# Weight sums on ScalarE, a normalisation on GpSimd, a residual added by TensorE in a routed transformer block

### What does this kernel compute?

```python
def _bit_quant(W):
    scale = jnp.clip(jnp.mean(jnp.abs(W), axis=-1, keepdims=True), 1e-05, None)
    return jnp.clip(jnp.round(W / scale), -1.0, 1.0) * scale

x = x + attention(_layernorm(x), ctx, ctx, Wq, bq, ..., Wo, bo)   # softmax over the 64 tokens, 16 heads
h = _layernorm(x) * ln_gamma + ln_beta
shared = silu(h @ _bit_quant(shared_w1).T) @ _bit_quant(shared_w2).T
probs = softmax(h @ router_w.T)
e = argmax(probs)                        # one expert for a token
routed = max(probs) * (silu(h @ _bit_quant(expert_w1[e]).T) @ _bit_quant(expert_w2[e]).T)
out = x + shared + routed
```

### What does the change do?

ScalarE makes |w| in three pieces and takes their sums along as it goes; VectorE only compares with the scales and multiplies by the signs; ScalarE then multiplies the second layer's signs by their scale. The last weight block moves from behind the chunks into round 15, and all blocks are loaded and prepared earlier. TensorE adds the residual into the output projection as an identity matmul, and ScalarE copies the sum to the rows. The second normalisation and its variance term move from VectorE to GpSimd; in the last round but one GpSimd makes the residual before the running count.

```diff
-        LATER = {2 * e + 1: e for e in range(1, BLOCKS - 1)}
+        LATER = {2 * e - 1: e for e in range(1, BLOCKS)}
 # SyncE
-                if k in (2, 4, 6, 8, 10, 12):
-                    load_ffn_weights(1 + k // 2)
-                if k == 13:
-                    load_ffn_weights(BLOCKS - 1)
+                if k % 2 == 0 and k < 2 * BLOCKS - 4:
+                    load_ffn_weights(2 + k // 2)
 # GpSimd
             def scale2(c, k):
+                pool.wait_ge(st2_chain, c * 4 + 4)
+                nc.gpsimd.tensor_scalar(w2var[:, :], mv2[:, :, 1], 1.0 + LN_EPS, LN_EPS * LN_EPS, ALU.mult, ALU.add).then_inc(stats2_done, 1)
                 pool.wait_ge(stats2_done, c + 1)
                 if k >= 1:
                     pool.wait_ge(n2_done, c * 2)
                 nc.gpsimd.tensor_tensor(rstd2[:, :], w2var[:, :], minus_half[:, :], ALU.pow).then_inc(rstd2_done, 1)
+            def normalise2(c, r):
+                pool.wait_ge(rstd2_done, c + 1)
+                for i in range(2):
+                    nc.gpsimd.tensor_scalar(rows[:, r, i, 0:D], rows[:, r, i, D:2 * D], mv2[:, i, 0:1], rstd2[:, i:i + 1],
+                                            ALU.subtract, ALU.mult).then_inc(n2_done, 1)
 # GpSimd, scatter
                 pool.wait_ge(row_done, c + 1)
+                pool.wait_ge(n2_done, (c + 1) * 2)
 # GpSimd, body
-                if has(k - 2) and k < NCH + 1:
+                if has(k - 2) and k < NCH:
                     add_seen(c - 2, k - 2)
                 if has(k - 1):
                     if k >= 3:
                         pool.wait_ge(x2_done, c - 2)
                     nc.gpsimd.tensor_tensor(x_res[:, 1 - r], x_all[:, c - 1], b_row[:, :].unsqueeze(1).to_broadcast([P, 2, D]),
                                             ALU.add).then_inc(res_ready, 1)
+                if k == NCH:
+                    add_seen(c - 2, k - 2)
                 if has(k - 1):
                     scale2(c - 1, k - 1)
+                    normalise2(c - 1, 1 - r)
 # TensorE
             def proj_o(c, before_it):
                 pe.wait_ge(attnT_ready, c + 1)
                 before_it()
+                pe.wait_ge(res_ready, c + 1)
                 for i in range(2):
-                    last = mm(y_bank(c)[:, i * P:(i + 1) * P], attnT[:, i * P:(i + 1) * P], woT[:, :], start=True, stop=True)
+                    mm(y_bank(c)[:, i * P:(i + 1) * P], attnT[:, i * P:(i + 1) * P], woT[:, :], start=True, stop=False)
+                    last = mm(y_bank(c)[:, i * P:(i + 1) * P], ident[:, :], x_res[:, c % 2, i, :], start=False, stop=True)
                 last.then_inc(y_done, 1)
 # TensorE, turn_weights
                 pe.wait_ge(w_rows_done, e + 1)
+                pe.wait_ge(w2_scaled, e + 1)
 # TensorE, body at k == NCH + 1
-                    pe.wait_ge(attn_done, NT)
-                    turn_weights(BLOCKS - 1, AV)
 # ScalarE
-            def abs_and_sign(e):
+            def abs_and_sums(e):
+                j = e % 2
                 act.wait_ge(ffn_w_loaded[e], 16)
                 if e >= 2:
                     act.wait_ge(w_rows_done, e - 1)
-                fn(w_abs[:, e % 2].rearrange("p a b -> p (a b)"), w_in[:, e].rearrange("p a b -> p (a b)"), ACT.Abs, scale=2.0)
+                for n, (m, a, b) in enumerate(((0, 0, P), (0, P, FE), (1, 0, FE))):
+                    fn(w_abs[:, j, m, a:b], w_in[:, e, m, a:b], ACT.Abs, scale=2.0, accum_out=w_sum[:, j, n:n + 1])
+            def signs(e):
                 fn(w_sign[:, e % 2].rearrange("p a b -> p (a b)"), w_in[:, e].rearrange("p a b -> p (a b)"), ACT.Sign).then_inc(w_abs_done, 1)
+            def scale_w2(e):
+                j = e % 2
+                act.wait_ge(w_rows_done, e + 1)
+                if e >= 2:
+                    act.wait_ge(w_turned, e - 1)
+                fn(w2_rows[:, j, :], w2_signs[:, j, :], ACT.Copy, scale=s2[:, j:j + 1]).then_inc(w2_scaled, 1)
+            def keep_rows(c, r, k):
+                act.wait_ge(y_done, c + 1)
+                if k >= 2:
+                    act.wait_ge(scattered[r], twos(c, r, -2) * 2)
+                fn(rows[:, r, :, D:2 * D], y_bank(c)[:, 0:CH].rearrange("p (a b) -> p a b", a=2), ACT.Copy).then_inc(x2_done, 1)
 # ScalarE, body
                     keep_xT(c + 3, 1 - r, k + 3)
+                if k in LATER:
+                    scale_w2(LATER[k])
...
+                if k == NCH:
+                    keep_rows(c - 1, 1 - r, k - 1)
...
-                if k == NCH + 1:
-                    keep_weights(BLOCKS - 1, AV)
...
                 if k in LATER:
                     keep_weights(LATER[k], AV)
-                if k + 2 in LATER:
-                    abs_and_sign(LATER[k + 2])
-                if k == NCH - 1:
-                    abs_and_sign(BLOCKS - 1)
+                if has(k - 1) and k < NCH:
+                    keep_rows(c - 1, 1 - r, k - 1)
+                if k + 1 in LATER:
+                    abs_and_sums(LATER[k + 1])
+                    signs(LATER[k + 1])
 # VectorE
-            def residual(c, r, k):
-                dve.wait_ge(y_done, c + 1)
-                dve.wait_ge(res_ready, c + 1)
...
-                v.tensor_tensor(rows[:, r, :, D:2 * D], y_bank(c)[:, 0:CH].rearrange("p (a b) -> p a b", a=2), x_res[:, r],
-                                ALU.add).then_inc(x2_done, 1)
-            def variance2(c):
...
-            def normalise2(c, r):
...
-            def quantise1(e):
+            def quantise(e):
...
-                v.tensor_reduce(w_sum[:, j, :], w_abs[:, j].rearrange("p l (c f) -> p (l c) f", f=P), X, ALU.add).then_inc(chain, 1)
...
-            def quantise2(e):
...
-                v.tensor_scalar(w2_over[:, j, :], w_abs[:, j, 1, :], s2[:, j:j + 1], s2[:, j:j + 1], ALU.is_gt, ALU.mult).then_inc(chain, 1)
-                dve.wait_ge(chain, n[0] + 3)
-                v.tensor_tensor(w2_rows[:, j, :], w2_over[:, j, :], w_sign[:, j, 1, :], ALU.mult).then_inc(w_rows_done, 1)
+                v.scalar_tensor_tensor(w2_signs[:, j, :], w_abs[:, j, 1, :], s2[:, j:j + 1], w_sign[:, j, 1, :],
+                                       ALU.is_gt, ALU.mult).then_inc(w_rows_done, 1)
 # VectorE, body: the calls of normalise2, residual and variance2 are gone;
-                if k + 2 in LATER:
-                    quantise1(LATER[k + 2])
                 if k + 1 in LATER:
-                    quantise2(LATER[k + 1])
+                    quantise(LATER[k + 1])
```

More of the change, by code:

```diff
@@ L97, in block_program @@
         w_sign = sb("w_sign", [P, 2, 2, FE], BF16)
-        w_sum = sb("w_sum", [P, 2, 4])
-        w2_sum = sb("w2_sum", [P, 2])
+        w_sum = sb("w_sum", [P, 2, 3])
         s2 = sb("s2", [P, 2])
         w1_rows = sb("w1_rows", [P, 2, FE], BF16)
-        w2_over = sb("w2_over", [P, 2, FE])
+        w2_signs = sb("w2_signs", [P, 2, FE], BF16)
         w2_rows = sb("w2_rows", [P, 2, FE])
@@ L227, in block_program @@
         w_rows_done = sem("w_rows_done")
+        w2_scaled = sem("w2_scaled")
         w_turned = sem("w_turned")
@@ L996, in _ @@
             keep_xT(1, 1, 1)
-            abs_and_sign(0)
+            abs_and_sums(0)
+            signs(0)
             q_hi(1, 1, 1)
@@ L1004, in _ @@
             normalise(3, 1, 3)
+            scale_w2(0)
             keep_weights(0, ST[0])
@@ L1170, in divide @@
                                 ALU.mult).then_inc(attn_done, 1)
-            def residual(c, r, k):
-                dve.wait_ge(y_done, c + 1)
-                dve.wait_ge(res_ready, c + 1)
-                if k >= 2:
-                    dve.wait_ge(scattered[r], twos(c, r, -2) * 2)
-                v.tensor_tensor(rows[:, r, :, D:2 * D], y_bank(c)[:, 0:CH].rearrange("p (a b) -> p a b", a=2), x_res[:, r],
-                                ALU.add).then_inc(x2_done, 1)
             def moments2(c, r):
@@ L1187, in aggregate2 @@
                 if k >= 1:
-                    dve.wait_ge(rstd2_done, c)
+                    dve.wait_ge(n2_done, c * 2)
                 for i in range(2):
@@ L1192, in aggregate2 @@
                     v.bn_aggr(mv2[:, i, :], stats2[:, i, :]).then_inc(st2_chain, 1)
-            def variance2(c):
-                dve.wait_ge(st2_chain, c * 4 + 4)
-                v.tensor_scalar(w2var[:, :], mv2[:, :, 1], 1.0 + LN_EPS, LN_EPS * LN_EPS, ALU.mult, ALU.add).then_inc(stats2_done, 1)
-            def normalise2(c, r):
[L1202 to L1205, removed]
             lg = M2[:, 0:2 * EXPERTS].rearrange("p (a b) -> p a b", a=2)
@@ L1263, in quantise1 @@
                     dve.wait_ge(w_turned, e - 1)
-                v.tensor_reduce(w_sum[:, j, :], w_abs[:, j].rearrange("p l (c f) -> p (l c) f", f=P), X, ALU.add).then_inc(chain, 1)
-                dve.wait_ge(chain, n[0] + 1)
-                v.tensor_scalar(s1[:, 2 * e:2 * e + 2], w_sum[:, j, 0:2], 0.5 / D, 1e-5, ALU.mult, ALU.max).then_inc(chain, 1)
-                dve.wait_ge(chain, n[0] + 2)
```

(23 more changed lines are left out.)

### What did one profiled run look like?

How to read it: one execution, slowest core, us unless ns; L and a number is a source line. 1 busy time by engine, 2 the same in 40 slices (tenths; PEclk the granted TensorE clock), 3 DMA queues, 4 the chain that set the end, 5 groups by cost and what they waited for, 6 DMA issues and landing times.

```text
span 319.3 us, 9971 instructions
## 1 busy us (share of the span) xinstructions
PE 246.3 (77%) x3342; PEld 206.5 (65%) x3342; DVE 201.7 (63%) x782; ACT 171.6 (54%) x428; POOL 126.2 (40%) x205
## 2 busy tenths in 40 slices
PE   7559999887988988988887887732489878887740
PEld 5237877766877767767776776521289877777730
DVE  5777698977878877877784665458234444444430
ACT  2446776756666756756744543513166755555510
POOL 5641125344244524524422413434006555545551
PEclk9858999999799979979978778755559999999965
DMA  6488868656646654454557001001324333233100
GB/s 205 117 210 231 215 154 231 156 156 163 151 136 151 173 143 117 117 135 120 118 142 175 20 19 35 18 17 68 102 67 115 107 100 97 88 95 90 39 32 0
DMA packets 66561, 36.93 MB, mean 116 GB/s; under 512 B 37438, under 2 KB 60098, under 8 KB 66512
## 3 DMA queue, kind: packets, MB, share of 16 engines
q1 hardware_dynamic: 63728, 29.94, 37.2%
q0 software_dynamic: 2784, 6.37, 5.5%
HBM read 20.47 MB, written 16.27 MB: 115 GB/s over the span
## 4 chain that ended last, share of the span: by engine, by line
PE 43%; issue 11%; another core or an unknown queue 11%; ACT 10%; DVE 10%; SPq 4%; DMA 2%; POOL 1%; POOLq 1%; ACTq 0%; DVEq 0%
PE bank L671 11%; PE bank L634 4%; ACT e_t L978 3%; PE bank L658 3%; PE bank L654 3%; PE bank L695 3%; PE bank L613 2%; PE bank L608 2%; PE bank L892 2%; PE bank L688 2%; ACT hT L986 2%; SPq L460 2%; PE bank L621 2%; SPq L458 2%
## 5 line engine op out<-in xcount | busy, mean ns | idle before, releaser
L585 POOL DMA_INDIRECT out<-o_rows,o_idx x39 | 39.6, 1014 | 51.9 <-DVE o_idx L1471 38.8
L978 ACT ACTIVATE e_t<-bank,lne 128x512 f32<-128x512 f32 x64 | 42.5, 686 | 24.4 <-PE bank L658 16.8
L1157 DVE TENSOR_REDUCE negmax<-bank 128x8 bf16<-128x512 f32 x64 | 41.7, 685 | 15.9 <-PE bank L634 11.1
L892 PE MATMUL bank<-t,g 128*128 128x128 f32 (+1 forms) x312 | 44.8, 292 | 7.9 <-issue 6.8
L892 PEld LDWEIGHTS bank<-t,g 128*128 128x128 f32 x312 | 40.0, 202 | 9.9 <-issue 8.7
L671 PE MATMUL bank<-v_t,e_t 128*64 128x18 f32 x1024 | 37.1, 216 | 6.1 <-ACT e_t L978 5.9
L558 POOL DMA_INDIRECT rows_by_expert<-rows,dest x32 | 32.2, 1007 | 21.2 <-POOL rows L546 12.9
L671 PEld LDWEIGHTS bank<-v_t,e_t 128*64 128x64 f32 x1024 | 34.3, 143 | 8.8 <-ACT e_t L978 4.1
L654 PE MATMUL bank<-negmaxT,sel 128*128 128x128 bf16 x256 | 37.9, 231 | 0.0
L658 PE MATMUL bank<-q_t,k_t 128*128 128x64 f16 x512 | 37.6, 200 | 0.0
L1460 DVE SCALAR_TENSOR_TENSOR o_part<-bank,in_rows 128x128 f32<-128x128 f32 x39 | 11.9, 346 | 40.4 <-remote 29.5
(11 more groups left out here) (163 smaller groups left out, 556.0 us busy)
## 6 DMA issues: line engine op xcount, KB each, us to landing
qk_terms<-qk_hl SPq DMA_DIRECT2D x64, 128.0 KB, 2.3
in_rows<-rows_by_expert SPq DMA_DIRECT2D x39, 130.0 KB
q_t<-qk_terms SPq DMA_DIRECT2D x16, 256.0 KB
k_t<-qk_terms SPq DMA_DIRECT2D x64, 64.0 KB
w_in<-in_ffn SPq DMA_DIRECT2D x9, 256.0 KB, 3.8
rows_by_expert<-zeros SPq DMA_DIRECT2D x8, 130.0 KB, 2.4
x_all<-in_x SPq DMA_DIRECT2D x4, 256.0 KB, 3.5
c_t<-in_ctx SPq DMA_DIRECT2D x4, 256.0 KB, 3.5
```

The costliest lines, as they stand in the source:

```text
L585: nc.gpsimd.indirect_dma_start(out, bass.IndirectOffsetOnAxis(ap=o_idx[:, r, i:i + 1], axis=0), o_rows[:, r, i, :], None, bounds_check=TOK ...
L892: last = mm(o, g32[:, r, w, c, i * TILE:(i + 1) * TILE], wt, start=(c == 0), stop=(c == 1))
L978: fn(e_t[:, i, hh].rearrange("p a b c -> p (a b c)"), ST[hh][:, :], ACT.Exp, bias=lne_col, scale=SCALE).then_inc(e_done[hh], 1)
L1157: v.tensor_reduce(negmax[:, i, 8 * hh:8 * hh + 8], A[hh][:, :].rearrange("p (a b) -> p a b", b=S), X, ALU.max, negate=True).then_inc(max_d ...
```

### How long did it take before?

| | before |
|---|---|
| median time | 323.88 us |
| profiled execution, own time | 321.02 us |
| its span | 319.3 us |
| mean granted TensorE clock | 0.862 |
| TensorE busy (weight loads) | 246.3 us, 77% (206.5 us) |
| VectorE busy | 201.7 us, 63% |
| ScalarE busy | 171.6 us, 54% |
| GpSimd busy | 126.2 us, 40% |

### What did the forecast say?

TensorE's own instruction order was taken to set the chunk loop's pace. 323.9 + 37 of costs - 12 absorbed by transfer waits - 2 at the end gave about 346 us, shaded to 341, range 323 to 355.

### Faster or slower?

Run time went up by 4.8%.

The changed kernel took 337.68 us (median of 10 runs, 332.22 to 348.53) against 323.81 us for the kernel before (median of 10): the ratio is 1.0478, with a 95% interval of 1.0375 to 1.058. It is slower by about 14 us.

What follows compares the result with a forecast made beforehand.

Steps and rivals of the forecast that it cites:

- The wait for x + b: Output projection waits for GpSimd's x + b, begun after the running count: about 1 us in even chunks, 0.4 odd; 10 us.
- The identity matmuls: Output projection's fp32 matmuls double, by an identity times the residual: another 1.06 us in each of 16 chunks, about 17 us.
- ScalarE, put at 10 us: In eight odd chunks copy, three-piece |w| and signs precede the exponentials: 1.2 us more than TensorE's delay costs; 10 us.
- VectorE's other savings are off the path: In the chunk loop VectorE does not stand in TensorE's chain of waits; its other savings were counted at nothing.
- Waits for transfers that absorb 12 us of delay: In chunk pairs, transfer waits (1.41 us in one) absorb perhaps 1 to 2 us each; 12 us with slower early chunks.
- The three costs: In the chunks: identity matmuls about 17 us, wait for x + b 10 us, ScalarE's work before the exponentials 10 us; 37 us.
- a shorter end: At the end, quantisation leaves VectorE's chain and GpSimd runs variance, power and normalisation without crossing engines: 2 us saved.
- The rival named: In the chunks VectorE's relief moves term stores and loads ahead; TensorE's gaps swallow the matmuls: about 316 us; chance 0.11.

### Why was the prediction right, and where its sum was not?

The main cause of the measured slowdown is a wait of TensorE. Its output projection was made to wait for x + b, which GpSimd begins only after the running count that TensorE releases just before that projection. The changed kernel has 15.1 us of idle TensorE there in 15 rounds. With only GpSimd's two operations exchanged, so that x + b comes first, the kernel took 321.58 us (ratio 1.0055 to the kernel before) in place of 337.68 (1.0478). With the residual back on VectorE, and all else as changed, it took 304.46 us (0.9561), and 321.23 us (1.0069) once this wait alone was put back. Both ways the wait is worth 4 to 5%, the size of the whole loss.

The forecast of 341 us (323 to 355), with slower as the likeliest, held: 337.68 us. Its terms, one by one:

- **The wait for x + b, put at 10 us: right mechanism, too small.** It was put at about 1 us in even rounds and 0.4 us in odd ones, in which weight transposes stand between count and projection. The trace shows 1.17 and 0.82 us in two neighbouring rounds: the transposes hide only 0.35 us. It sums to 15.1 us of idle time and 14 to 17 us of kernel time. A part of the cost is clock: between first and last projection the granted clock is 0.94 with the residual on VectorE and 0.89 with this wait put back; the two levels that it mixes are 1.2 and 2.4 GHz. Of the 15.3 us by which the wait lengthens that stretch, 8.7 us are idle time, and 6.6 us are longer busy time of the same matmuls (143.5 to 150.1 us). The fall of the clock agrees in direction with the Trainium skill ("TensorE: Matmul & The Clock Gate", section "What's actually happening"), by which a TensorE that idles falls to the lower level.
- **The identity matmuls, put at 17 us: oversized.** The row used, 1.06 us for the projection's two matmuls, is from a round at half clock. After the change the two identity matmuls add 0.22 us each at full clock and up to 0.44 us at half. Leaving them out, and the residual with them, brought 0.0095 of the ratio while the wait stood (337.68 to 332.02 us) and 0.031 without it (321.58 to 313.38 us): 3 to 10 us, with intervals of about 0.01.
- **ScalarE, put at 10 us: near in size, wrong in place and reason.** The prediction had the weight work of the changed kernel in odd rounds and blamed its length. It moved to even rounds. What costs, as far as the rows show, is that the new 0.38 us copy stands ahead of it and waits for the projection, so that the weight work no longer fills the time before the scores: with wait and matmuls gone and only the copy left, the kernel took 313.38 us against 304.46, and TensorE's attention matmuls waited 12.9 us for exponentials in place of 4.3. No run put the copy behind the weight work.
- **"VectorE's other savings are off the path": this step failed.** The chain of waits in the rounds that were read had no VectorE in it, and its savings there were put at nothing. With the residual back on VectorE, all the rest of the change is a gain of 4.4% (304.46 us against 319.21), nearly all of it in the rounds, where TensorE's idle time fell from 24.7 to 13.0 us. Before, TensorE waited 14.4 us for hT, ScalarE's copy of the transposed normalised rows; in that kernel it waits 0.9 us for hT and 2.5 us for GpSimd's normalisation. The shares of the earlier normalisation, of the shorter VectorE queue and of the earlier weights were not taken apart.
- **Waits for transfers that absorb 12 us of delay: not seen.** The row behind it, 1.41 us, names no transfer ("another core or an unknown queue"), and TensorE was already multiplying the query and key terms when that wait ended. With the residual moved alone, in the kernel before, such unnamed waits did not absorb the delay but grew: ScalarE's largest came to 20.1 us, and the kernel took 361.10 us against 319.21. They are gone in the changed kernel and in the one with the residual back on VectorE, so the other parts of the change remove them; what they wait for stays open.
- **Why it still came out near.** The three costs were put at 37 us; the residual's move adds 29 us by the ratios (0.9561 to 1.0478), or 33 by the medians of two series. What works against them was put at 14 us, as absorbed delay and a shorter end, and measured as 14 to 15 us (304.46 against 319.21), as relief in the rounds. The prediction's sum comes to 347 us (it says 346), and the rest down to 341 was taken off by judgement. That the parts add up to nearly the measured time is partly luck, since they do not agree one by one. The rival named was that VectorE's relief moves transfers ahead and closes TensorE's gaps. The gaps do get smaller without the residual's move, by 11.7 us, but that transfers do it is not shown, and the costs are larger.

### What carries over to other kernels?

Before an engine is made to wait for another, ask what that other engine does just before in its own order: here a 0.72 us sum of inputs that are long there stood behind a count that the waiting engine itself had just released, and exchanging two lines was worth 14 to 16 us. An instruction that waits for a late result also delays all that is queued behind it; whether a short copy behind the work that could fill the wait does better was not tried here. A saving on an engine that the chain of a few rounds doesn't show may still be on the path, through the buffers that it helps to release.

### What did the runs show of the hardware?

- The same normalisation of 128 x 128 values with two per-row scalars took 343 ns on VectorE (median) and 796 ns on GpSimd (mean 886, largest 1,282). The Trainium skill ("GPSIMD Engine Reference", section "8. Key points") has VectorE about twice as fast for elementwise work; here it is 2.3 times by medians. The move was still part of a change that gained 4.4% without the residual's move; its own share is not known.
- ScalarE's sum along the way is not free: each |w| piece brought a second instruction of 188 ns. Three pieces and their sums took 0.98 us from start to start (102.83 to 103.81), against 0.52 us for the |w| in one piece before (105.71 to 106.23).
- A wait of TensorE can cost more than the idle time that goes with it: with x + b ahead of the count the rounds became 17.2 us shorter, of which 9.0 us were idle time and 8.2 us busy time of the same instructions (157.6 to 149.4 us), with the granted clock of that stretch at 0.95 in place of 0.90.
